# Four graph layers on one core: an ending in another order, and normalisations moved ahead of other VectorE work

**Trace summary.** The page is one execution under the profiler, slowest core; times in us unless marked ns, Lnnn a source line. Parts: engine busy times, 40 slices in busy tenths (PEclk is TensorE's granted clock), DMA queues, the critical chain, the costliest instruction groups (busy, mean ns, idle before and its releaser), DMA issues.

```text
span 469.7 us, 8319 instructions
## 1 busy us (share of the span) xinstructions
PE 439.6 (94%) x2802; PEld 348.3 (74%) x2802; DVE 394.5 (84%) x1219; ACT 220.9 (47%) x421; POOL 289.3 (62%) x402
## 2 busy tenths in 40 slices
PE   8987899999999999999999999999999999989890
PEld 5665568967789668977599668987699668986590
DVE  2678968989989899989999898989999998965766
ACT  3442295416833477326853467326753368303010
POOL 1245658556955768646874768646884769644532
PEclk9999999999989999999999999999999999998996
DMA  7899596009930099006960099106960001000012
GB/s 228 207 178 215 92 201 132 2 0 152 208 90 1 26 187 221 17 2 111 199 137 2 15 187 213 38 0 112 204 135 1 1 1 45 2 1 0 0 42 50
DMA packets 64335, 42.96 MB, mean 91 GB/s; under 512 B 6953, under 2 KB 56358, under 8 KB 64294
## 3 DMA queue, kind: packets, MB, share of 16 engines
q1 hardware_dynamic: 64294, 42.44, 46.5%
HBM read 38.23 MB, written 4.19 MB: 90 GB/s over the span
## 4 chain that ended last, share of the span: by engine, by line
PE 68%; DVE 16%; SPq 7%; issue 4%; DMA 2%; POOL 2%; ACT 0%; POOLq 0%; DVEq 0%
PE bank L669 11%; PE bank L525 11%; PE bank L580 9%; PE bank L547 8%; PE bank L612 4%; PE bank L817 4%; PE bank L564 3%; PE bank L681 3%; PE bank L589 3%; DVE x L1201 3%; DVE hT L1196 3%; PE bank L555 3%; PE bank L645 2%; SPq L447 2%; DMA adjn_both<-adj 2%
## 5 line engine op out<-in xcount | busy, mean ns | idle before, releaser
L612 PE MATMUL bank<-w,hT 128*128 128x128 f32 x512 | 64.9, 278 | 2.4 <-ACT hT L1003 2.4
L612 PEld LDWEIGHTS bank<-w,hT 128*128 128x128 f32 x512 | 61.2, 194 | 3.0 <-ACT hT L1003 3.0
L525 PE MATMUL bank<-adjT,x1s 128*128 128x512 f32 (+2 forms) x144 | 58.7, 558 | 4.7 <-DVE x1s L1409 4.7
L580 PE MATMUL bank<-aggT,w 128*128 128x512 f32 x128 | 62.0, 607 | 0.0
L669 PE MATMUL bank<-vs,adjT 128*128 128x128 f32 x512 | 61.3, 275 | 0.0
L1003 ACT ACTIVATE hT<-hT,rmsc 128x512 f32<-128x512 f32 x64 | 42.6, 713 | 38.8 <-DVE hT L1196 38.7
L669 PEld LDWEIGHTS bank<-vs,adjT 128*128 128x128 f32 x512 | 59.2, 192 | 0.0
L1662 POOL TENSOR_TENSOR x1b<-r,bl 128x512 f32<-128x512 f32 x16 | 27.9, 1743 | 36.6 <-DVE r L1404 36.6
L525 PEld LDWEIGHTS bank<-adjT,x1s 128*128 128x128 f32 x144 | 26.3, 196 | 31.0 <-issue 24.2
L957 ACT ACTIVATE hT<-bank,b1c 128x512 f32<-128x512 f32 x56 | 40.6, 726 | 14.5 <-PE bank L580 14.5
L547 PE MATMUL bank<-adjT,xin 128*128 128x384 f32 (+2 forms) x192 | 46.3, 384 | 0.0
(11 more groups left out here) (150 smaller groups left out, 958.8 us busy)
## 6 DMA issues: line engine op xcount, KB each, us to landing
adjR<-adj SPq DMA_DIRECT2D x56, 256.0 KB, 6.9
adjn_both<-adj SPq DMA_DIRECT2D x56, 256.0 KB, 6.9
xin<-x SPq DMA_DIRECT2D x56, 64.0 KB, 5.8
out<-yout SPq DMA_DIRECT2D x56, 64.0 KB, 6.1
adjn_both<-adj SPq DMA_DIRECT2D x2, 512.0 KB, 4.7
adjn_both<-adj SPq DMA_DIRECT2D x1, 1024.0 KB, 9.1
gw<-L_gnn_W SPq DMA_DIRECT2D x1, 640.0 KB
gw<-L_gnn_W SPq DMA_DIRECT2D x5, 128.0 KB
```

What stands on the lines that cost most here:

```text
L525: last = mm(bank[3 + s][:, lo * P:hi * P], x1s[r][s][:, j, :], adjT[r][s][:, j, lo * P:hi * P], start=(j == 0), stop=(j == NB - 1))
L580: mm(hidden_bank(s, k)[:, :], w1[:, k * P:(k + 1) * P], aggT[s][:, :], start=True, stop=True).then_inc(hid_ps, 1)
L612: last = mm(b[:, i * P:(i + 1) * P], hT[s][:, k, i * P:(i + 1) * P], w2[:, k, :], start=(k == 0 and i == 0), stop=(k == HB - 1 and i == NB ...
```

**Old kernel.**

| | before |
|---|---|
| time, median of 3 runs | 470.42 us (468.78 to 470.8) |
| profiled execution | 471.76 us, span 469.7 us |
| PE busy | 439.6 us, 94% |
| VectorE (DVE) busy | 394.5 us, 84% |
| GpSimd (POOL) busy | 289.3 us, 62% |
| ScalarE (ACT) busy | 220.9 us, 47% |
| chain that ended last | PE 68%, DVE 16%, SPq 7%, issue 4%, POOL 2%, DMA 2% |

**Task.**

```python
x = _layernorm(x + _L0_gnn_ref(...))   # (adj @ x) @ W1, rmsnorm, silu, @ W2
x = _layernorm(x + _L1_gnn_ref(...))   # d^-1/2 adj d^-1/2 @ (x @ W) + b
...
```

```python
# layer 0
        neighbor_sum = jnp.einsum('bnm,bmd->bnd', adjacency, x)
        agg = epsilon * x + neighbor_sum
        h = jnp.einsum('bnd,dh->bnh', agg, W1) + b1
        h = jax.nn.silu(_rmsnorm(h, rms_weight))
        out = jnp.einsum('bnh,hd->bnd', h, W2) + b2
# layer 1
        d_inv_sqrt = (jnp.sum(adj, axis=-1) + 1e-05) ** (-0.5)
        adj_norm = d_inv_sqrt[..., :, None] * adj * d_inv_sqrt[..., None, :]
        support = jnp.einsum('bni,io->bno', x, weight)
        return jnp.einsum('bnm,bmo->bno', adj_norm, support) + bias
# layer 2, five groups of joints
            h = _graph_conv(x_g, adj_g, W1[g], b1[g])
            out_g = _graph_conv(h, adj_g, W2[g], b2[g])
            fused = fused.at[:, idx, :].add(norm_w[g] * out_g)
# layer 3
        A_norm = s_out[:, :, None] * adj * s_in[:, None, :]
        L = eye[None, :, :] - A_norm
        neighbor = jnp.einsum('bij,bjf->bif', L, xn)
        pre = xn @ W_self + neighbor @ W_neigh
        return jax.nn.softplus(pre)
```

**Patch.**

- Layer 3's neighbour values (`values_rest`) in the full bodies no longer wait for `r2_sb`, the residual adds of the joints.
- In the first body the normalisation of graph 1 (`l0_norm(1)`) goes ahead of the row sums of the next pair. In the last full body (t = 7) both `l0_norm` go ahead of the sums (`tz`, `pre`) of pair 6's layer 3.
- In the ending TensorE makes two of graph 14's four wide neighbour products ahead of the joints' projections, then the other two, then graph 15's four, which stood behind the joints' product and graph 14's projection before; both projections follow. A `keep_busy` of half width goes, and the wait for `tz_sb` moves to a later one. ScalarE and VectorE are re-ordered to match: VectorE adds both softplus sums of pair 6 first, then both residuals of layer 1, then one set of statistics.
- In the last layer 3, graph 14's products are finished while sixteen products of graph 15 follow, and VectorE adds graph 14's softplus sum ahead of graph 15's `tz` and `pre`.

```diff
@@ values_rest
                         if not one:
                             pe.wait_ge(r1_sb, c(s))
-                        elif s == 0:
-                            pe.wait_ge(r2_sb, c(1))
@@ TensorE, start of the ending
                     for s in range(2):
                         for j in range(NB):
                             neighbours1(s, j, 0, 1, yj_ps)
+                    pe.wait_ge(yjT_sb, 1)
+                    for j in range(2):
+                        neighbours1(0, j, 1)
                     for s in range(2):
                         guard_prev(pe, pre_sb, t, 1 + s)
                         project1(s, 0, 1, yjT_sb, o1j_ps, 2 * u)
+                    for j in range(2, NB):
+                        neighbours1(0, j, 1)
                     for j in range(NB):
-                        neighbours1(0, j, 1)
+                        neighbours1(1, j, 1)
@@ TensorE, behind the joints' product
                 if not one:
-                    project1(0, 1)
-                    for j in range(NB):
-                        neighbours1(1, j, 1)
-                    pe.wait_ge(tz_sb, 2 * u)
-                    keep_busy(1, NODES // 2, 1)
-                    project1(1, 1)
+                    for s in range(2):
+                        pe.wait_ge(r1j_sb, s + 1)
+                        project1(s, 1)
@@
                 if two_:
                     last.then_inc(hg_ps, 1)
                     if not one:
+                        pe.wait_ge(tz_sb, 2 * u)
                         keep_busy(1, NODES, 1)
@@ TensorE, layer 3
                     transpose_joints()
-                    neighbours3(1, range(1, NB))
-                    values_joints()
-                    self3(0)
                     if one:
+                        neighbours3(1, range(1, NB))
+                        values_joints()
+                        self3(0)
                         self3(1)
-                    neighbours3(0, (0,))
-                    if not one:
+                        neighbours3(0, (0,))
+                    else:
+                        neighbours3(1, (1,))
+                        values_joints()
+                        self3(0)
+                        neighbours3(0, (0,))
+                        neighbours3(1, range(2, NB))
                         self3(1)
                     neighbours3(1, (0,))
@@ ScalarE
                 if not one:
                     neighbours1(0, 1)
+                    neighbours1(1, 1)
...
-                if not one:
-                    neighbours1(1, 1)
@@ VectorE
                 if ending(t):
 
-                    l1_residual(0, 1)
-                    l1_stats(1, slots=(0,))
                     softplus_sum(t - 2, 0)
                     softplus_sum(t - 2, 1)
+                    l1_residual(0, 1)
                     l1_residual(1, 1)
-                    l1_stats(1, slots=(1,))
+                    l1_stats(1)
@@
                     l0_residual(1)
                     l0_stats(1)
+                if t == 0:
+                    l0_norm(1)
                 if t < PAIRS - 1:
                     next_row_sums()
@@
                 if ending(t):
                     result(t - 2, 1)
+                if t == PAIRS - 1:
+                    l0_norm(0)
+                    l0_norm(1)
                 for s in range(2):
-                    if one and (t or s):
+                    if one and 0 < t < PAIRS - 1:
                         l0_norm(s)
@@
+                    if ending(t) and s == 0:
+                        softplus_sum(t - 1, 0)
                 if ending(t):
-                    for s in range(2):
-                        softplus_sum(t - 1, s)
-                        softplus_stats(t - 1, s)
+                    softplus_stats(t - 1, 0)
+                    softplus_sum(t - 1, 1)
+                    softplus_stats(t - 1, 1)
                     for s in range(2):
                         result(t - 1, s)
```

**Outcome.** Faster: a run takes 1.2% less time than it did.

| | before | after |
|---|---|---|
| time, median | 470.8 us (468.35 to 476.4, 17 runs) | 466.1 us (463.89 to 467.77, 17 runs) |
| ratio after / before | | 0.9884, 95% interval 0.9861 to 0.9907 |
| profiled execution | 471.76 us, span 469.7 us | 464.63 us, span 462.6 us |

A forecast was written before the change was run, and what follows sets the result against it. The prediction took TensorE, busy 94% of the span, as the bound, so its idle time counts. Removed wait 3.1, first body 1.2 and ending 3.8 sum to 8.1 us: 470.4 - 8.1 = 462.3 us, range 459.3 to 466.3.

The forecast's parts named there:

- All 3.1 us of the removed wait come back: Layer 3's neighbour values no longer wait for the joints' residual adds; wait ended last in 7 pairs, 3.1 us all gained.
- First body: 1.4 us earlier, count 1.2: First pair: graph 1's normalisation, put ahead of the row sums, starts 1.4 us earlier; TensorE waits for its product; 1.2 us counted.
- The transposes behind it come later by under 1 us and are not yet needed: First pair: adjacency transposes behind the moved normalisation come under 1 us later, and are not yet needed.
- Ending: 4.2 us to the start of GpSimd's chain, count 3.8: Ending: GpSimd's chain starts at about 431.6, 4.2 us earlier; 3.8 us counted, since the joint chain must keep pace.
- The last layer gets no term: Last layer: re-ordered products end no earlier; VectorE's saved add is nearly eaten by its softplus wait; no gain counted.
- The way to slower: VectorE late, six wide products slow on a fallen clock, removed waits reappearing elsewhere: 473 us; chance of slower 0.02.

**Why the prediction had the direction right and the size too large.**

462.3 us was forecast, a gain of 8.1 us; it was 466.1 us, a gain of 4.7 us by the medians (5.5 us by the means), inside the range near its upper end. The measured gain has two sources of about equal size. One is a wait that went in seven bodies, that of layer 3's neighbour values for the residual adds of the joints: 2.4 us, and alone it gave ratio 0.9951 (interval 0.9928 to 0.9975). The other is the re-ordered ending: 2.35 us by the traces, and alone 0.9944 (interval 0.9916 to 0.9972). The normalisation moved ahead of the row sums in the first body gave nothing and cost up to 0.5 us. So the traces add up to 4.3 to 4.75 us, at the lower end of what the interval of the whole change allows (0.9 to 1.4%, 4.4 to 6.5 us). Four of the 17 runs of before took 473.9 us or more and none of the changed kernel more than 467.8; that the new ending meets TensorE's lower clock less often would fit this and is not shown.

- **"All 3.1 us of the removed wait come back": the step was right in kind, mis-sized.** A body got 0.34 us shorter (53.13 to 52.79 us), not 0.44. The wait ended last, but the next one stood close behind it: the second graph's products now wait until 403.90 us for ScalarE's copy of its transposed rows. Seven times 0.34 is 2.4 us. The copy could have been read in the trace of before, where it ran from 406.10 to 406.77 while the products started at 406.50.

- **"First body: 1.4 us earlier, count 1.2": this step failed.** The forecast took the time of the normalisation's start for that of its end. It started right when its scale was ready, but its four operations took 2.05 instead of 1.11 us, since GpSimd's bias add of the other graph ran at the same time; VectorE stood still from 46.62 to 47.78 us, and that add ended at 47.77. In the old order the add ran beside the row sums, a reduction that it did not slow: 2.29 us beside it, 2.29 us at the start of the kernel with GpSimd idle until its last 0.2 us. With the move alone the second scaled output of layer 0 (`x1s`) came 6.42 us after the first, just as with the old order where the load of the next adjacency was there in time, and the next body's came 0.5 us later than without it (55.49 against 55.01 us). The starting point was also too good: in the trace of before VectorE waited 0.58 us for that load, and where the load was there in time the old order started the normalisation 0.71 us behind its scale, not 1.4. With GpSimd's add held back until both graphs were normalised, the operations took 1.11 us in both places, the next body's first `x1s` came 53.75 us after that of the first body (54.68 in the old order with the same wait removed, so 0.93 us of the 1.2 came), and the kernel took 462.74 us, ratio 0.9828 to before. The Trainium skill, SBUF — State Buffer, section "Who interferes with whom", states that `tensor_scalar` in a two-port mode and a GpSimd instruction hold a shared port pair exclusively, the later one blocking fully, and that `tensor_reduce` never contends on trn2; by that rule one expects a standstill beside the add and none beside the row sums, and these traces agree with both, 2.05 against 1.11 us and no change in the 2.29 us.

- **"The transposes behind it come later by under 1 us and are not yet needed": the size failed, and the rest is open.** The adjacency transposes started 9.22 us after the first `x1s` instead of 7.02 to 7.47, so 1.8 to 2.2 us later, and TensorE then waited 0.3 us in the second body for a VectorE result (`sqT`) that it waited for in no trace with the old order. Whether that wait comes from the later transposes was not tested; it is a part of the 0.5 us, and the other part was not traced.

- **"Ending: 4.2 us to the start of GpSimd's chain, count 3.8": right in kind, about twice too large.** The two traces compared here differ by 3.5 us at that point (18.61 against 15.11 us after the `x1s` of graph 14, the first of the last pair), but 1.57 us of it went with TensorE's lower clock, 0.50 in 424 to 426 us in the trace of before. A run with the same old ending at full clock had 17.04 us there, so the change gave 1.93 us. The forecast had read its starting point from a stretch at the lower clock: it priced the new products at 0.69 us each but left four old ones at 1.03. The other miss, 0.8 us, is again the standstill beside GpSimd, 0.95 us: the last sum of pair 6, forecast 0.6 us earlier, ended 0.2 us later (6.18 against 5.97 us). With GpSimd's add held back the chain starts 0.95 us earlier, at 14.16 us, where the forecast had it at 14.3 (431.6 - 417.27).

- **What carried the ending.** Six wide products in one piece, no longer split by the joint input and a projection, gave 1.14 us together with the new order of ScalarE's and VectorE's work around them; which of these it takes was not tested. Both normalisations ahead of pair 6's sums gave 0.79 us, since TensorE's wait for graph 15's `x1s` fell from 1.54 to 0.37 us. The joint chain kept pace, as the forecast had asked of it: the joints' products ended at 434.83 us, while VectorE still waited (1.37 us, until 435.44) for GpSimd's power before it normalised.

- **"The last layer gets no term": mis-sized, by 0.4 us.** From the transposed joints to the last result it took 14.15 us with the old order and 13.75 us with the new. With graph 14's softplus added early, it takes 5.99 us instead of 6.72 from graph 15's `tz` (in the profile `xh<-bank,scal`) to the last result, 0.73 us less. The wait for the softplus, which the forecast held against it, took 0.33 us back: that last `tz` starts 7.76 us after the joints' transposes instead of 7.43.

- **The way to slower did not come.** It needed a clock fallen in the gap ahead of the six wide products. They took 4.04 us for six, at full clock, in all five traces with the new order.

**What to carry to other kernels.**

Before a VectorE operation is moved, look at what GpSimd does at its new place: the same four operations took 1.11 us alone and 2.05 us beside an add of GpSimd, and one wait on GpSimd's side gave 2.3 us in the trace, as much as the whole re-ordered ending (2.35 us). When a wait is removed, look for what ends next behind it: 0.10 of each 0.44 us stayed because a copy ended 0.3 us after the removed one. Look at the granted clock of a stretch before its length is used as the starting point of a forecast: here 1.57 us of a 4.2 us term went with a lower clock that another trace of the same ending did not have.

**What the hardware showed that was not expected.**

- **VectorE beside GpSimd.** Four `tensor_scalar` operations (128x128, float32, both sides in SBUF) took 1.11 us alone and 2.05 to 2.06 us when GpSimd's add had started first. It also works the other way: GpSimd's add took 1.26 us beside a reduction or with VectorE standing still, and 1.77 us where it began 0.05 us behind VectorE's product of 0.69 us with two SBUF inputs. The reduction of the row sums (2.29 us), and VectorE's sum `pre`, which reads one side from PSUM (0.69 us at 418.18, beside an add that ran until 418.61), kept their times beside it. A short operation shows it too: VectorE's clipping of the joints' outputs took 0.90 us beside a GpSimd add in the full bodies and 0.29 us in the ending.
- **TensorE's clock.** After a wait of 1.5 us at the same place of the ending the granted clock fell to 0.50 in two traces (of the kernel before and of the one with only the wait of the neighbour values removed) and stayed at 1.00 in two others (only the first body's order changed; the ending changed but its normalisations not moved). What makes the difference is open. The fall cost 1.57 and 1.60 us up to the start of GpSimd's chain.
